# A two-block attention program on one core: the query's norm moved from the rotated query to the scores, keys padded per head, both rotary products made before the swap, and one order of work for both blocks

## The diff under test

- **Query norm on the scores.** A query tile is no longer scaled: `scale` and `norm_rows` exist for key tiles alone. The four numbers per token and pair that are left of the query's norm stay token-major in `rqs`, and a new step `weigh` on POOL multiplies the score differences of a unit by them, between the difference (DVE) and the exponent (ACT). The maximum is taken before.
- **Keys padded per head.** The zeros move from the query to the key: `kz` holds each key tile twice, with two DVE instructions of 64 partitions; the rotated query goes straight into `qT`. The matmuls of `scores` have 32 columns of weights (one window of queries) and 128 moving columns, and four of them fill the four 32-row strips of the bank. Their number stays.
- **Both rotary products in one pass.** DVE multiplies the PSUM result by the cosine and the sine table in one instruction of 1024 elements into `turned`; the sine half is what is swapped, and its table is stored swapped to fit. ACT's copy to `raw` and POOL's product with the sine table go; POOL's sum stays.
- **Moved and resized.** `hn_lo` and the upper half of `xs_lo` go from DVE to POOL, and so do the first eight weight splits. `xs` has three buffers, `pxT` two.
- **One order.** `order` merges the lists of A and B: a place p of B stands at 33.3 + 0.69 p among the places of A. Waits on `end_a` move from the head of B to the steps that need it; others wait for part of A: PE's `heads` for A's last exponent, DVE's and ACT's for its last weighted sum. `xT` shares memory with B's buffers now, so it is saved to device memory and brought back for the output.
- All other places of the table are new as well.

```diff
-NRAW, NSWAP, NSQ = 4, 4, 4
+NROT, NSWAP, NSQ = 4, 4, 4
+NRQ, NXS = 4, 3
...
+AFTER, UNIT = 33.3, 0.69
+EARLY = 11.1
 START, UP = 7.6, 0.0
 PLACES = {
-    "rotate": dict(gpsimd=1.9),
+    "rotate": dict(gpsimd=1.4),
...
-    "scale": dict(tensor=3.7, vector=4.0),
+    "scale": dict(tensor=3.15, vector=3.25),
...
+    "weigh": dict(gpsimd=-0.4),
-    "scores": dict(tensor=-0.25, vector=0.2, scalar=0.35),
+    "scores": dict(tensor=-0.45, vector=-0.15, scalar=0.15),
...
     for n in range(NT):
         put(n / 2, "heads", n)
-        put(n / 2, "scale", n)
+        if tile(n)[3]:
+            put(n / 2, "scale", n)
...
+def order(engine):
+    first = [(8 * b + 12.5, ("save", b)) for b in range(B)] if engine == "sync" else order_a(engine)
+    second = [(AFTER + UNIT * place, step) for place, step in order_b(engine)]
+    return [step for _, step in sorted(first + second, key=lambda p: p[0])]
...
+    early_a = (s_weighted, 2 * NG * (B - 1))
+    late_a = (s_weighted, 2 * NG * B)
...
     def tensor(engine):
...
             elif kind == "heads":
...
-                pe.wait_ge(s_xlo, 2 * (i * B + b + 1))
+                for s_ in s_xlo:
+                    pe.wait_ge(s_, i * B + b + 1)
                 pe.wait_ge(*split_done(i, which, half))
-                pe.wait_ge(s_cos, n - 1)
+                pe.wait_ge(s_exp, B * NG * 2 * AG)
+                pe.wait_ge(s_turned, n - 1)
...
             elif kind == "scores":
...
-                    pe.wait_ge(*bank_n.empty("scale", scaled_tile(n, j)))
-                    for s_ in range(2):
-                        for w_ in range(2):
...
-                            m = engine.matmul(bank(4)[64 * w_:64 * w_ + 64, (j * 2 + s_) * 64:][:, 0:64],
-                                              qz[:, m_, win, :, :].rearrange("p h q -> p (h q)"),
-                                              kT[:, m_, win * WIN:(win + 2) * WIN], start=False, stop=last,
...
+                    pe.wait_ge(s_rot, query_tile(n, j) + 1)
+                    pe.wait_ge(*bank_n.empty("scale", query_tile(n, j) + MU))
+                    for w_ in range(4):
...
+                        m = engine.matmul(bank(4)[WIN * w_:WIN * (w_ + 1), j * P:(j + 1) * P], qT[:, m_, t0:t0 + WIN],
+                                          kz[:, m_, :, t0:t0 + 2 * WIN], start=False, stop=j == MU - 1 and w_ == 3,
...
     def vector(engine):
...
             elif kind == "heads":
...
-                if n >= 2 * GT:
-                    dve.wait_ge(*bank_n.empty("scale", n - 2 * GT))
+                both = bank(n % 2).rearrange("p (o q) -> p o q", o=1).broadcast_to([P, 2, T])
+                dve.wait_ge(*late_a)
+                dve.wait_ge(s_rot, n - NROT + 1)
                 dve.wait_ge(s_sq, n + 1)
-                engine.scalar_tensor_tensor(out=u[:, slot, :], in0=bank(n % 2), scalar=vec(("ks" if which else "qs", i)),
-                                            in1=tabs[:, 2 * which, :], op0=ALU.mult, op1=ALU.mult).then_inc(s_cos, 1)
+                engine.scalar_tensor_tensor(out=turned[:, n % NROT, :, :], in0=both, scalar=vec(("ks" if which else "qs", i)),
+                                            in1=tabs[:, 2 * which:2 * which + 2, :], op0=ALU.mult,
+                                            op1=ALU.mult).then_inc(s_turned, 1)
...
             elif kind == "scale":
...
-                if which == 0:
-                    for hp in range(2):
...
-                        m = engine.tensor_tensor(qz[s_, m_, :, hp, :], u[s_, slot, :].rearrange("p (w q) -> p w q", q=WIN),
-                                                 nb[s_, :].rearrange("p (w q) -> p w q", q=WIN), ALU.mult)
...
-                else:
-                    engine.tensor_tensor(kT[:, m_, WIN:], u[:, slot, :], nb, ALU.mult).then_inc(bank_n.empties(*step), 1)
+                for hp in range(2):
...
+                    m = engine.tensor_tensor(kz[s_, m_, hp, WIN:], u[s_, n % GT, :], nb[s_, :], ALU.mult)
...
-            elif kind == "feature_major":
...
-                engine.tensor_tensor(hn_lo[:, :], hn, hn_hi[:, :].bitcast(F32), ALU.subtract).then_inc(s_hlo, 1)
...
     def scalar(engine):
...
             elif kind == "heads":
...
-                if n >= NRAW:
-                    act.wait_ge(*swapped_in(n - NRAW))
                 act.wait_ge(s_heads, n + 1)
-                engine.mul(raw[:, n % NRAW, :], bank(n % 2), vec(("ks" if which else "qs", i))).then_inc(s_raw, 1)
...
             elif kind == "scores":
...
                 act.wait_ge(s_pt, n)
-                act.wait_ge(s_sdiff, n + 1)
+                act.wait_ge(s_weigh, n + 1)
...
     def gpsimd(engine):
...
+            elif kind == "weigh":
...
+                r_ = rqs[:, n // TT % NRQ, n % TT, :].rearrange("p (k o) -> p k o", o=1).broadcast_to([P, HU, 2 * WIN])
+                pool.wait_ge(s_parts, 2 * (n // TT) + 1)
+                pool.wait_ge(s_sdiff, n + 1)
+                engine.tensor_tensor(sdiff[:, :, :], sdiff[:, :, :], r_, ALU.mult).then_inc(s_weigh, 1)
             elif kind == "rotate":
...
                 pool.wait_ge(*swapped_in(n))
-                engine.tensor_tensor(swapped[:, s_, :], swapped[:, s_, :], tabs[:, 2 * which + 1, :],
-                                     ALU.mult).then_inc(s_sin, 1)
...
-                pool.wait_ge(s_cos, n + 1)
-                engine.tensor_tensor(u[:, slot, :], u[:, slot, :], swapped[:, s_, :], ALU.add).then_inc(s_rot, 1)
+                pool.wait_ge(s_turned, n + 1)
+                if which:
+                    if n >= UT:
+                        pool.wait_ge(*bank_n.empty("scale", n - UT))
+                else:
+                    pool.wait_ge(s_scb, (n // (2 * UT) - 1) * BATCH + half * TT + TT)
+                engine.tensor_tensor(u[:, n % GT, :] if which else qT[:, m_, :], turned[:, n % NROT, 0, :],
+                                     swapped[:, n % NSWAP, :], ALU.add).then_inc(s_rot, 1)
...
     def sync(engine):
...
             elif kind == "swap":
...
-                sp.wait_ge(s_raw, n + 2)
+                sp.wait_ge(s_turned, n + 2)
...
             elif kind == "fetch":
...
-                if n:
-                    sp.wait_ge(*bank_b.full("apply", n - 1))
+                if n >= 2:
+                    sp.wait_ge(*bank_b.full("apply", n - 2))
...
+            elif kind == "save":
...
+                engine.dma_start(saved[b], xT[:, b, :]).then_inc(s_saved, 16)
...
 def constants():
...
-                                               two(np.cos(fr) * inv), two(np.sin(fr) * inv * s2)], axis=1))
+    over = np.arange(P) ^ 1
+    c["tabs"] = np.ascontiguousarray(np.stack([two(np.cos(fr) * sc), two(np.sin(fr) * sc * s2)[over],
+                                               two(np.cos(fr) * inv), two(np.sin(fr) * inv * s2)[over]], axis=1))
```

510 lines of the change are left out of this document (279 added, 231 removed).

## The program it belongs to

```python
def attn_layer(x, Wqkv, qs, ksc, Wo):      # x: 4 x 512 x 128; 16 heads of 64
    q, k, v = jnp.split(x @ Wqkv, 3, -1)   # per head
    q = l2norm(q) * qs
    k = l2norm(k) * ksc
    q = q * cos * scale + rotate_half(q) * sin * scale
    k = k * cos * inv + rotate_half(k) * sin * inv
    out = local_attention(q, k, v)         # windows of 32 queries, 64 keys each, softmax(8 * q @ k)
    return out @ Wo
for i in range(DEPTH):                     # 6 layers
    x = attn_layer(shift_tokens(x), Wqkv[i], q_scale[i], k_scale[i], Wo[i]) + x
    x = ffn_layer(shift_tokens(x), ...) + x
```

## The kernel as it stood

| what | value |
|---|---|
| median of 3 runs | 2097.86 us (2093.43 to 2105.32) |
| the profiled execution's own time | 2095.02 us |
| its span, first to last instruction | 2093.2 us |
| busy share of the span | PE 88%, DVE 80%, POOL 73%, ACT 68% |
| mean granted clock of TensorE | 0.968 of full speed |
| transfers | 273 MB, mean 131 GB/s |

### Profiler output for the unedited kernel

How to read it: one execution, slowest core, us unless ns; L and a number is a source line. 1 busy time by engine, 2 the same in 40 slices (tenths; PEclk the granted TensorE clock), 3 DMA queues, 4 the chain that set the end, 5 groups by cost and what they waited for, 6 DMA issues and landing times.

```text
span 2093.2 us, 52081 instructions
## 1 busy us (share of the span) xinstructions
PE 1846.3 (88%) x19668; PEld 1318.8 (63%) x19668; DVE 1682.0 (80%) x3043; ACT 1432.4 (68%) x2567; POOL 1535.8 (73%) x1874
## 2 busy tenths in 40 slices
PE   5999996589999899989999999998898999899985
PEld 2444443367777677766676667776676676667764
DVE  4877874698888888888888888888888888888872
ACT  2456565467777777776777678767777777777763
POOL 5112110699898988998888988889889898988860
PEclk9999998799999999999999999999999999999997
DMA  2000000344444544445444444445444444544441
GB/s 54 1 1 1 1 1 30 117 154 166 158 162 160 170 163 150 163 163 171 156 159 155 163 158 165 163 152 168 161 160 166 151 165 149 175 160 157 155 145 56
DMA packets 163574, 273.38 MB, mean 131 GB/s; under 512 B 23230, under 2 KB 85116, under 8 KB 163196
## 3 DMA queue, kind: packets, MB, share of 16 engines
q1 hardware_dynamic: 163324, 270.05, 38.5%
HBM read 70.74 MB, written 51.38 MB: 58 GB/s over the span
## 4 chain that ended last, share of the span: by engine, by line
PE 36%; POOL 32%; DVE 12%; issue 8%; ACT 5%; DMA 5%; SPq 1%; POOLq 0%; DVEq 0%; ACTq 0%
POOL u L1268 9%; POOL swapped L1264 9%; POOL px L1259 5%; PE psum L695 4%; DMA pxT<-scratch 4%; PE psum L516 3%; PE psum L518 3%; PE psum L517 3%; PE psum L673 3%; PE psum L734 3%; DVE qz L920 3%; PE psum L569 3%; PE psum L592 2%; PE psum L706 2%; PE psum L583 2%
## 5 line engine op out<-in xcount | busy, mean ns | idle before, releaser
L1268 POOL TENSOR_TENSOR u<-u,swapped 128x512 f32<-128x512 f32 x384 | 497.2, 1295 | 30.1
L1264 POOL TENSOR_TENSOR swapped<-swapped,tabs 128x512 f32<-128x512 f32 x384 | 499.1, 1300 | 0.0
L900 DVE SCALAR_TENSOR_TENSOR u<-psum,vecs,tabs 128x512 f32<-128x512 f32 x384 | 286.1, 745 | 30.5 <-ACT sq L1086 24.8
L1083 ACT ACTIVATE raw<-psum,vecs 128x512 f32<-128x512 f32 x384 | 264.0, 687 | 61.0 <-PE psum L518 53.9
L1259 POOL TENSOR_TENSOR px<-px,rd 128x512 f32<-128x512 f32 x192 | 207.3, 1080 | 123.2 <-DVE rd L939 123.1
L1131 ACT COPY onT<-psum 128x512 f32<-128x512 f32 x192 | 112.0, 583 | 265.1 <-PE psum L695 265.1
L673 PEld LDWEIGHTS psum<-kT,qz 128*64 128x64 f32 x6144 | 199.2, 139 | 144.6 <-DVE kT L924 60.9
L673 PE MATMUL psum<-kT,qz 128*64 128x64 f32 x6144 | 230.1, 227 | 64.4 <-DVE kT L924 56.6
L920 DVE TENSOR_TENSOR qz<-u,psum 64x512 f32<-64x512 f32 x384 | 261.4, 681 | 24.6 <-PE psum L661 21.8
L695 PE MATMUL psum<-pxT,v 128*64 128x64 f32 x6144 | 223.4, 228 | 37.0 <-DMA pxT<-scratch 36.4
L695 PEld LDWEIGHTS psum<-pxT,v 128*64 128x64 f32 x6144 | 203.6, 143 | 45.3 <-DMA pxT<-scratch 44.8
(11 more groups left out here) (175 smaller groups left out, 3987.2 us busy)
## 6 DMA issues: line engine op xcount, KB each, us to landing
swapped<-raw SPq DMA_DIRECT2D x384, 256.0 KB, 2.6
scratch<-pt SPq DMA_DIRECT2D x192, 256.0 KB, 2.1
pxT<-scratch SPq DMA_DIRECT2D x384, 128.0 KB, 2.8
v<-v SPq DMA_DIRECT2D x192, 192.0 KB, 2.5
w_raw<-in_wqkv SPq DMA_DIRECT2D x36, 256.0 KB, 3.1
v<-v SPq DMA_DIRECT2D x144, 64.0 KB, 2.1
wo<-in_wo SPq DMA_DIRECT2D x12, 256.0 KB, 3.2
w_raw<-in_w SPq DMA_DIRECT2D x12, 170.5 KB, 2.9
```

Source lines behind the costliest of these rows:

```text
L900: engine.scalar_tensor_tensor(out=u[:, slot, :], in0=bank(n % 2), scalar=vec(("ks" if which else "qs", i)), in1=tabs[:, 2 * which, :], op0 ...
L1083: engine.mul(raw[:, n % NRAW, :], bank(n % 2), vec(("ks" if which else "qs", i))).then_inc(s_raw, 1)
L1264: engine.tensor_tensor(swapped[:, s_, :], swapped[:, s_, :], tabs[:, 2 * which + 1, :], ALU.mult).then_inc(s_sin, 1)
L1268: engine.tensor_tensor(u[:, slot, :], u[:, slot, :], swapped[:, s_, :], ALU.add).then_inc(s_rot, 1)
```

## Expected

PE (7.43 us) and DVE (7.39) were taken as level bounds of the loop; with 0.57 us unused, a turn is 8.0 us. 2095.0 - 112 (loop) - 28 (passage) + 2 (end) = 1957 us, range 1890 to 2035.

## Measured

The kernel now needs 6.1% less time.

The changed kernel takes 1970.64 us (median of 4 runs, 1967.49 to 1975.51) against 2096.94 us (4 runs, 2093.43 to 2105.32): a ratio of 0.9394, interval 0.9360 to 0.9429. The forecast was 1957 us, 1890 to 2035: 0.7% too fast, inside the range. The profiled execution took 1975.51 us, the slowest of the four; against it, the like of the execution that the forecast started from, the forecast is 18.5 us too fast.

What follows compares the result with a forecast made beforehand.

Steps and rivals of the forecast that it cites:

- DVE's 7.39 us a turn: DVE's need per loop turn: 7.32 us, plus 1.04 for the longer rotary pass, less 0.68 and 0.29 for work removed.
- The four-strip price: Scores on PE: with four 32-row strips filled at once, a 128-column matmul takes about 36 ns, 1.2 us a unit, unchanged.
- slower: Rival, chance 0.05: only two strips fill at once, 74 ns a score matmul, loop turn some 9.1 us, 2159 us in all.
- The width changes: PE changes its array width two times more a turn, 0.11 us each, 0.22 us together.
- The stall: PE's wait of the scores for the last key tile, once a batch: 0.41 us a turn, counted as gone.
- The waits counted at nothing: Loop: the exponent's delay behind `weigh`, and POOL's query sum waiting for old scores (some 0.8 us a turn), counted as nothing.
- PE's turn of 7.43 us: PE's need per loop turn: 7.84 us, less 0.63 for spreading matmuls and norm transposes, plus 0.22 for width changes.
- Stay as they are: The last eight of the 191 loop turns have no tiles left and save nothing.
- the waiting moves: Rival, chance 0.22: DVE waits behind POOL's queue, 0.9 us a turn unused, turn 8.3 us, 2012 us in all.
- PE is not a bound at all: Rival, chance 0.15: only DVE bounds the loop, 0.2 us unused, turn 7.6 us, 1884 us in all.
- The passage: From block A to B: first tile near 346 instead of 374.4 us, 28 us saved; first scores 43.7 us later, as before.

Runs made afterwards that it cites:

- no_table_loads: Changed kernel with the feed-forward's Gelu taken as the identity, so ACT loads no function tables in the loop: 1943.5 us, ratio 0.9257.
- low_part_on_pool: Changed kernel with the second half of the shifted input's low part moved from DVE to POOL as well: 1966.6 us, ratio 0.9359.
- two_products: Changed kernel without the product of the weights' low part in the query and key projections, two PE matmuls a turn fewer: 1960.9 us, ratio 0.9341.
- half_key_product: Changed kernel with the key product for one of a tile's two heads left out, one DVE instruction a turn less: 1904.9 us, ratio 0.9081.
- up_later: Changed kernel with the feed-forward's up projection placed later on PE and DVE, and PE's value step slightly later: 1976.0 us, ratio 0.9429.
- values_earlier: Changed kernel with the value step 0.35 turns earlier on every engine, three input buffers kept: 2021.8 us, ratio 0.9626.

## Afterwards

### Why the prediction was right, and where its size was off

- **The prices held.** `turned`, `weigh`, one matmul of the scores and DVE's 7.39 us a turn came within 6%. The four-strip price, for which only a row of another shape stood, was right, and with it the "slower" rival fell.
- **The width changes** cost 0.20 us for two in the place shown, where 0.22 was taken. PE's timeline, where wide matmuls follow each other 0.23 us apart:

```profile
1151.60 0.39 PE L560 MATMUL psum<-xs_hi,wqk_lo 128*128 128x512 f32 x1
1151.92 1.15 PE L735 MATMUL psum<-pxT,v 128*64 128x64 f32 x32
...
1158.73 0.50 PE L702 MATMUL psum<-rnT,selr 128*128 128x512 f32 x1
1159.07 0.39 PE L558 MATMUL psum<-xs_hi,wqk_hi 128*128 128x512 f32 x1
```

  0.32 us into the narrow ones and 0.34 us behind the first wide one: 0.09 and 0.11 us more than 0.23.
- **The stall** went, as forecast. Which of the three reasons given for that did it (the third buffer, less of the input on DVE, the earlier place of the key product) wasn't tried one by one; nor was the loop's gain taken apart by the parts of the change.
- **The waits counted at nothing** were nearly so: `weigh` costs 0.06 us a turn, and POOL's sum waits for old scores 37.8 us in 148 turns, of which little shows on DVE's list (`turned` for POOL's sums 9.1 us, `pt` for `px` 2.9).
- **The step that was mis-sized** is PE's turn of 7.43 us in the sum 7.43 + 0.57 = 8.0. Measured were 7.62 + 0.49 = 8.11: PE's unused time came out below the 0.57 us, and PE's need was 0.19 us too low. The subtraction of 0.63 us for the spreading matmuls and the norm transposes took the busy time of their groups. But PE's records overlap by much more than a little: in 152 turns of the kernel before, its groups add up to 10.65 us a turn where PE is busy for 7.89. Counted from the start of a record to the start of the next one, or to its own end if that comes first, the two groups held PE for 0.82 us a turn before and 0.47 after, which is 0.35 us less and not 0.63. The fence above shows one: the spreading matmul lasts 0.50 us, and the next matmul starts after 0.34. The 0.28 us more than account for the 0.19; the scores, 0.05 us lower by the same count, took some of it back, and the smaller terms weren't taken apart.
- **The miss in us.** A turn of 8.11 in place of 8.0 is 20 us of the 183 turns. The other 8 us of the 28 are the turn of before, which is 8.57 us over all 183 and not 8.61 as in the stretch that was read.
- **The mean hid where the unused time lies.** F takes 11.69 us and the others 6.56 to 8.85, and in F both engines wait for ACT, whose table loads cost 24 us of the loop (no_table_loads). DVE's wait there is not new: 21.8 us in 18 times now, 24.8 us in 18 times in the stretch of 1300 us before, where it was put down to PE. PE's wait for ACT there, 19.3 us or 0.13 us a turn, is not among PE's waits of before, and no term of the prediction has it. F did not get shorter (the turn with the gate took 10.89 us before, by the same means), while the other seven fell from 58.1 to 53.6 us. That comparison is not of like with like: F now holds the late half of the low part, which stood in another turn before. Before, the two halves and DVE's part of the gate (`hid`) lie in different turns, which begin at 1161.42 and 1214.04 us. After, the half in the second fence lies in the F that begins at 1160.97, whose `hid` was shown with no_table_loads:

```profile
1166.91 2.98 DVE L890 TENSOR_TENSOR xs_lo<-rT,xs_hi 64x512 fp32r<-64x512 f32 x2 [0.66 <-ACT xs_hi L1076]
...
1217.43 2.11 DVE L977 SCALAR_TENSOR_TENSOR hid<-psum,vecs,hid 128x512 f32<-128x512 f32 x3 [1.35 <-PE psum L518]
```

```profile
1171.46 1.48 DVE L922 TENSOR_TENSOR xs_lo<-rT,xs_hi 64x511 fp32r<-64x511 f32 x1
```

  low_part_on_pool takes those 1.48 us out, and F falls by 1.57.
- **"Stay as they are"** was wrong for the last eight turns, 9.4 us less; which part of the change did that wasn't tried. The two misses have opposite signs, so the whole time came nearer to the forecast than the loop did.
- **The rival "the waiting moves"** was near in size: DVE leaves 8.11 - 7.38 = 0.73 us a turn unused, between the forecast's 0.61 and the rival's 0.9. Its reason was not: DVE hardly waits for POOL's queue.
- **The rival "PE is not a bound at all"** had more to it than its 0.15: two_products shows that 0.47 us of PE a turn are worth 0.06. But it named a turn of 7.6 us, and half_key_product shows why that isn't reached: with 0.675 us less on DVE, PE stops the loop at 7.77. The page it drew on (Trainium Kernel Development and Optimization, of the Trainium skill, Performance Expectations) prefers the weight-load share for judging how close a kernel is to the chip's peak. Whether PE binds a turn it tells less plainly here: it is 64% in turn 1, which PE does bind, and 58% in turn 4, which it does not, while the matmul busy share is 100% and 78%.
- **The passage**: the first tile came at 352.2 in place of 346 us, since A itself ran longer in this execution (below); from A's last sum to the first scores it took 39.9 us in place of 44. So there is luck in the 29.2 us for 28: the first tile came 22 us earlier and not 28, and what stands behind it, up to the first row maximum, was 7 us shorter, which had not been counted.

### What to carry to other kernels

Where a loop has one stage in every eighth turn, read the busy times turn by turn before adding an engine's load up: the bound changes within the batch, and time taken from an engine counts only in its own turns, or is waited for in the next. Price a group of matmuls that is to go by the starts of neighbouring records, since their busy times overlap. Judge a small edit by the stretch that it touches, between two like events of the trace, rather than by the whole time. And when a step is moved out of a long wait, look at what it displaces: up_later and values_earlier differ from better orders by the places of one or two steps.
